# Two layers of graph attention: another form for the attention of the last quad but one, with its carries, additions and normalisations on other engines

## What was changed

For three graphs of quad LAST-1 attention changes from the form by tokens to that by features, as the fourth has it already. All four are transposed on VectorE into the buffers that the steps before use, and are carried: graphs 0 and 1 by SyncE, 2 and 3 by ScalarE. In the earlier steps of the second layer, too, the carries of graphs 2 and 3 are now issued by ScalarE, behind its exponentials. The residual additions of quad LAST-1 go from VectorE to GpSimd. The normalisation (x - mean) * rstd of seven of the last eight graphs goes to ScalarE, as x * rstd + shift, with shift = -mean * rstd made on GpSimd; VectorE keeps the last graph's. VectorE's work of the last step is put in another order (for step LAST the blocks of graph 3 of quad LAST-1 are transposed before the residuals of graphs 2 and 3), the last step's stores are all issued by SyncE, the loads of the last quad's residuals are issued one step earlier, and the turned probabilities of graph 1 of the last quad get a tile of their own (turned_last). The diff, without the declarations (turned_last, shift, and the semaphores shift_set and last_ln_set):

```diff
@@ -258,11 +263,11 @@
-            return a == LAST or a == LAST - 1 and b < TOKENS_FIRST
+            return a == LAST
-            return QB * (a - G) + b - (TOKENS_FIRST if a == LAST - 1 else 0)
+            return QB * (a - G) + b
@@ -277,11 +282,8 @@
-        def blocks1(a, b):
-            if a == LAST - 1:
-                return v_first[a % 2][:]
+        def blocks1(b):
             return (x1_turned + [bo_row[:], bv1_row[:]])[b]
@@ -291,7 +293,7 @@
             if a == LAST and b == 1:
-                return x1_turned_pair[:].rearrange("p i d -> p (i d)").rearrange("p (n k) -> p n k", n=BLK)
+                return turned_last[:].rearrange("p (n k) -> p n k", n=BLK)
             if b < 2:
@@ -300,8 +302,20 @@
         def store_y(eng, a, b):
-            eng.wait_ge(ln_set, QB * a + b + 1)
+            if a == LAST and b == QB - 1:
+                eng.wait_ge(last_ln_set, 1)
+            else:
+                eng.wait_ge(ln_set, QB * a + b + 1)
             eng.dma_start(out[a - G, b], res_of(a, b)).then_inc(y_out[b], 16)
+        def carry_attention(eng, a, b):
+            need(eng, sum_set, QB * a + b - 3)
+            eng.wait_ge(at1_blocks_set, blocks_before(a, b) + 1)
+            for n in range(BLK):
+                eng.dma_start(attention_turned(b)[:, n].rearrange("p c f -> p (c f)"),
+                              blocks1(b)[n * SQ:(n + 1) * SQ].rearrange("p (n k) -> p n k", n=BLK)
+                              ).then_inc(at1_in[b], 16)
@@ -358,16 +372,6 @@
                     sp.dma_start(prob_t[b][:, n], turned_of(a, b)[n * SQ:(n + 1) * SQ]).then_inc(prob_t_in[b], 16)
-            def carry_attention(a, b):
-                need(sp, sum_set, QB * a + b - 3)
-                sp.wait_ge(at1_blocks_set, blocks_before(a, b) + 1)
-                for n in range(BLK):
-                    sp.dma_start(attention_turned(b)[:, n].rearrange("p c f -> p (c f)"),
-                                 blocks1(a, b)[n * SQ:(n + 1) * SQ].rearrange("p (n k) -> p n k", n=BLK)
-                                 ).then_inc(at1_in[b], 16)
@@ -398,9 +402,11 @@
                     finished(f, 3)
-                    if a < LAST:
+                    for b in range(QB):
+                        load_res(a, b)
+                    if s == LAST - 1:
                         for b in range(QB):
-                            load_res(a, b)
+                            load_res(LAST, b)
@@ -414,29 +420,24 @@
                 if s == LAST:
-                    for b in range(QB):
-                        load_res(LAST, b)
+                    carry_attention(sp, a, 0)
                     turn_probs(LAST, 0)
+                    carry_attention(sp, a, 1)
                     turn_probs(LAST, 1)
-                    carry_attention(a, 3)
                     turn_probs(LAST, 2)
                     turn_probs(LAST, 3)
-                    store_y(sp, a, 1)
-                    store_y(sp, a, 3)
-                    store_y(sp, LAST, 1)
-                    store_y(sp, LAST, 3)
+                    for q in range(a, LAST + 1):
+                        for b in range(QB):
+                            store_y(sp, q, b)
                     return
                 if la == 1:
-                    carry_attention(a, 0)
-                    carry_attention(a, 1)
+                    carry_attention(sp, a, 0)
+                    carry_attention(sp, a, 1)
                 turn_probs(s, 0)
-                if la == 1:
-                    carry_attention(a, 2)
-                    carry_attention(a, 3)
                 turn_probs(s, 1)
@@ -690,13 +691,13 @@
                 pe.wait_ge(masked_set, masked + 3)
-                attend_tokens(a, 0)
+                attend(a, 0)
                 pe.wait_ge(masked_set, masked + 4)
-                attend_tokens(a, 1)
+                attend(a, 1)
                 values(a, 2)
                 pe.wait_ge(masked_set, masked + 5)
-                attend_tokens(a, 2)
+                attend(a, 2)
                 pe.wait_ge(masked_set, masked + 6)
@@ -710,8 +711,7 @@
                 pe.wait_ge(v_set, QB * LAST + 1)
-                pe.wait_ge(sum_set, QB * a + TOKENS_FIRST)
-                pe.wait_ge(at1_blocks_set, blocks_before(a, QB - 1) + 1)
+                pe.wait_ge(at1_blocks_set, blocks_before(a, 2) + 1)
                 last_values(0)
@@ -774,6 +774,18 @@
                     last.then_inc(exp_set, 1)
+            def last_values_out(i):
+                cols = slice(i * D // 2, (i + 1) * D // 2)
+                act.wait_ge(v_done, V_LAST + i + 1)
+                need(act, att_done, QB * (LAST - 1) + QB)
+                act.activation(v_of(LAST, QB - 1)[:, cols], ring[HALF_VALUES[i]][:, cols], ACT.Copy
+                               ).then_inc(v_set, 1)
+            def normalise_rows(a, b):
+                act.wait_ge(shift_set, QB * (a - LAST + 1) + b + 1)
+                act.activation(res_of(a, b), res_of(a, b), ACT.Identity, bias=shift[b], scale=rstd[b]
+                               ).then_inc(ln_set, 1)
@@ -808,6 +820,9 @@
                     values_out(s, 3)
+                if la == 1:
+                    carry_attention(act, a, 2)
+                    carry_attention(act, a, 3)
                 if s == G - 1:
@@ -833,24 +848,24 @@
                 exps(LAST, 1)
-                exps(LAST, 2)
+                exps(LAST, 2, [0])
                 values_out(a, 2)
-                exps(LAST, 3, [0])
+                exps(LAST, 2, [1])
                 values_out(a, 3)
-                exps(LAST, 3, [1])
+                exps(LAST, 3)
                 values_out(LAST, 0)
+                carry_attention(act, a, 2)
+                carry_attention(act, a, 3)
                 values_out(LAST, 1)
+                normalise_rows(a, 0)
                 values_out(LAST, 2)
-                for i in range(2):
-                    cols = slice(i * D // 2, (i + 1) * D // 2)
-                    act.wait_ge(v_done, V_LAST + i + 1)
-                    need(act, att_done, QB * (LAST - 1) + QB)
-                    act.activation(v_of(LAST, QB - 1)[:, cols], ring[HALF_VALUES[i]][:, cols], ACT.Copy
-                                   ).then_inc(v_set, 1)
-                store_y(act, a, 0)
-                store_y(act, a, 2)
-                store_y(act, LAST, 0)
-                store_y(act, LAST, 2)
+                normalise_rows(a, 1)
+                normalise_rows(a, 2)
+                normalise_rows(a, 3)
+                last_values_out(0)
+                last_values_out(1)
+                for b in range(QB - 1):
+                    normalise_rows(LAST, b)
@@ -941,10 +956,7 @@
                     dve.wait_ge(turned_set, 2 * (QB * a + b) - 2)
-                elif a == LAST and b == 1:
-                    dve.wait_ge(at1_in[0], 64 * (LAST - 1 - G))
-                    dve.wait_ge(at1_in[1], 64 * (LAST - 1 - G))
-                else:
+                elif a < LAST or b == 0:
                     need(dve, att_done, QB * (a - 1) + b + 2)
@@ -967,7 +979,7 @@
-                if G < a < LAST - 1:
+                if a > G:
                     dve.wait_ge(at1_in[b], 64 * (a - G))
@@ -975,7 +987,7 @@
                     dve.wait_ge(x1_bias_set, FIRST_LAYER)
-                dve.transpose(blocks1(a, b).rearrange("p (n c f) -> p c n f", n=BLK, c=NC),
+                dve.transpose(blocks1(b).rearrange("p (n c f) -> p c n f", n=BLK, c=NC),
                               ring[att_bank(a, b)][:].rearrange("p (c q n) -> p c n q", c=NC, n=BLK)
@@ -987,10 +999,7 @@
                 dve.wait_ge(att_done, QB * a + b + 1)
-                if a == LAST:
-                    dve.wait_ge(last_x_in[b], 16)
-                else:
-                    dve.wait_ge(x_in[b], 16 * (a + 1))
+                dve.wait_ge(last_x_in[b], 16)
                 dve.tensor_tensor(res_of(a, b), ring[att_bank(a, b)][:], res_of(a, b), ALU.add).then_inc(sum_set, 1)
@@ -999,6 +1008,8 @@
                 dve.wait_ge(stats_set, done)
+                if a == LAST:
+                    dve.wait_ge(ln_set, done - QB)
                 dve.bn_aggr(mean_var[b], stats[b]).then_inc(mean_set, 1)
@@ -1015,6 +1026,7 @@
                 dve.wait_ge(stats_set, V_LAST + 2)
+                dve.wait_ge(ln_set, QB * LAST)
                 dve.bn_aggr(mean_var[b], last_stats[:]).then_inc(mean_set, 1)
@@ -1023,7 +1035,8 @@
                 dve.tensor_scalar(res_of(a, b), res_of(a, b), mean_var[b][:, 0:1], rstd[b],
-                                  ALU.subtract, ALU.mult).then_inc(ln_set, 1)
+                                  ALU.subtract, ALU.mult
+                                  ).then_inc(last_ln_set if a == LAST else ln_set, 1)
@@ -1034,10 +1047,10 @@
                     residual0(f, b)
-                elif not by_tokens(f, b):
+                elif by_tokens(f, b):
+                    residual_tokens(f, b)
+                else:
                     residual1(f, b)
-                else:
```

(70 more changed lines are left out.)

## The program it belongs to

```python
def _layernorm(x, axis=-1, eps=1e-5):
    m = jnp.mean(x, axis=axis, keepdims=True)
    v = jnp.var(x, axis=axis, keepdims=True)
    return (x - m) / jnp.sqrt(v + eps)
...
def _L1_gnn_ref(x, adj, Wq, bq, Wk, bk, Wv, bv):
    H, HD = (8, 64)
    b, n, _ = x.shape
    q = (x @ Wq + bq).reshape(b, n, H, HD)
    k = (x @ Wk + bk).reshape(b, n, H, HD)
    v = (x @ Wv + bv).reshape(b, n, H, HD)
    scores = jnp.einsum('bihd,bjhd->bhij', q, k) / jnp.sqrt(jnp.float32(HD))
    mask = jnp.where(adj == 0, jnp.float32(-1000000000.0), jnp.float32(0.0))
    scores = scores + mask[None, None, :, :]
    weights = jax.nn.softmax(scores, axis=-1)
    out = jnp.einsum('bhij,bjhd->bihd', weights, v)
    return out.reshape(b, n, H * HD)
...
    x = _layernorm(x + _L0_gnn_ref(x, adj, ...), axis=-1)   # ends with out @ Wo + bo
    x = _layernorm(x + _L1_gnn_ref(x, adj, ...), axis=-1)
```

## Baseline

| what | value |
|---|---|
| time, median of 3 | 396.04 us |
| profiled execution | 395.82 us, span 394.0 us (core 3, the slowest; the others 391.2 to 393.5) |
| TensorE matmul busy | 382.7 us, 97% of the span |
| VectorE, ScalarE, GpSimd busy | 256.3, 201.1, 171.1 us |
| granted TensorE clock, mean over the span | 0.988 (core 3) |
| granted TensorE clock, 350 to 360 us / 380 to 394 us | 0.86 / 0.91 |
| GpSimd addition of the out bias, 128x512 (L1170) | 1281 ns, mean of 16 |
| GpSimd inverse deviation, 128x1 (L1183) | 633 ns, mean of 32 |
| last VectorE instruction ends | 391.5 us |

### Its profile

How to read it: one execution, slowest core, us unless ns; L and a number is a source line. 1 busy time by engine, 2 the same in 40 slices (tenths; PEclk the granted TensorE clock), 3 DMA queues, 4 the chain that set the end, 5 groups by cost and what they waited for, 6 DMA issues and landing times.

```text
span 394.0 us, 7548 instructions; the slowest of 8 cores (391.2 to 394.0 us)
## 1 busy us (share of the span) xinstructions
PE 382.7 (97%) x2538; PEld 324.6 (82%) x2538; DVE 256.3 (65%) x901; ACT 201.1 (51%) x644; POOL 171.1 (43%) x163
## 2 busy tenths in 40 slices
PE   6999999999999999999999999999999999988994
PEld 5988878888888888888888898888988898877884
DVE  2663934476932949509479685880789269939985
ACT  3645962592333942329934287042684269348310
POOL 1150258163655438535208637761166205404521
PEclk9899999999999999999999999999999999998998
DMA  7999556122667134688624674567445833576664
GB/s 198 269 354 287 120 123 176 40 54 55 155 167 214 21 88 119 158 218 255 124 91 108 166 201 117 111 168 183 128 100 115 228 94 71 133 192 146 214 185 160
DMA packets 53463, 60.15 MB, mean 153 GB/s; under 512 B 6272, under 2 KB 37760, under 8 KB 53376
## 3 DMA queue, kind: packets, MB, share of 16 engines
q1 hardware_dynamic: 52320, 58.36, 57.1%
q10 hardware_dynamic: 1104, 1.31, 0.9%
HBM read 27.93 MB, written 15.73 MB: 111 GB/s over the span
## 4 chain that ended last, share of the span: by engine, by line
PE 79%; issue 5%; SPq 5%; DVE 4%; DMA 2%; ACT 2%; POOL 2%; POOLq 0%; DVEq 0%
PE ring L511 37%; PE ring L520 29%; PE ring L547 6%; PE ring L558 5%; SPq L368 3%; SPq L360 2%; PE ring L489 2%; DMA x_raw<-x_feat 2%; ACT prob L773 2%; DVE prob L930 2%; POOL norm L1183 1%; DMA prob_t<-prob_t 1%; POOL prob L1175 1%; DVE x_turned L951 0%; DVE norm L1000 0%
## 5 line engine op out<-in xcount | busy, mean ns | idle before, releaser
L1175 POOL TENSOR_TENSOR prob<-prob,inv_sum 128x512 f32<-128x512 f32 x64 | 66.8, 1069 | 99.9 <-DVE inv_sum L938 99.9
L930 DVE CUSTOM_DVE_ANT_0 prob<-ring,mask 128x128 f32<-128x128 f32 x256 | 55.3, 286 | 83.6 <-PE ring L547 81.4
L773 ACT ACTIVATE prob<-prob,neg_max 128x128 f32<-128x128 f32 x256 | 99.0, 394 | 12.1 <-DVE neg_max L930 12.1
L753 ACT ACTIVATE k_full<-ring,bk_col 128x512 f32<-128x512 f32 x32 | 37.9, 1214 | 64.3 <-PE ring L511 64.3
L1165 POOL TENSOR_TENSOR xt_lo<-x_raw,xt_hi 128x512 fp32r<-128x512 f32 x30 | 42.0, 1418 | 26.3 <-DVE xt_hi L888 26.3
L759 ACT ACTIVATE q_full<-ring,bq_col 128x512 f32<-128x512 f32 x32 | 22.1, 689 | 60.7 <-PE ring L511 60.7
L511 PE MATMUL ring<-xt_hi,w_hi_q 128*128 128x512 f32 x128 | 50.2, 392 | 0.0
L511 PE MATMUL ring<-xt_lo,w_hi_q 128*128 128x512 f32 x128 | 49.8, 389 | 0.0
L511 PE MATMUL ring<-xt_hi,w_lo_q 128*128 128x512 f32 x128 | 49.8, 389 | 0.0
L773 ACT ACTIVATION_READ_ACCUMULATOR prob<-prob,neg_max 128x1 f32 x256 | 49.6, 194 | 0.0
L520 PE MATMUL ring<-w_hi_v,xt_hi 128*128 128x512 f32 x124 | 49.6, 400 | 0.0
(11 more groups left out here) (98 smaller groups left out, 687.6 us busy)
## 6 DMA issues: line engine op xcount, KB each, us to landing
x_raw<-x_feat SPq DMA_DIRECT2D x32, 256.0 KB, 6.9
prob_t<-prob SPq DMA_DIRECT2D x64, 128.0 KB, 2.7
prob_t<-prob_t SPq DMA_DIRECT2D x60, 128.0 KB, 2.7
x_res<-x_tok SPq DMA_DIRECT2D x28, 256.0 KB, 5.1
x_feat<-x_turned SPq DMA_DIRECT2D x64, 64.0 KB, 2.1
x_tok<-x_res SPq DMA_DIRECT2D x16, 256.0 KB, 2.3
out<-x_res SPq DMA_DIRECT2D x10, 256.0 KB, 3.1
prob<-w_q SPq DMA_DIRECT2D x2, 512.0 KB, 7.6
```

Of the source, the lines that this page charges most:

```text
L753: act.activation(key_columns(m), key_bank_view(s, m), ACT.Identity, bias=bk_col[layer_of(s)][:, m:m + 1]).then_inc(k_set, 1)
L773: last = act.activation(prob[b][:, i, n, :], prob[b][:, i, n, :], ACT.Exp, bias=neg_max[b][:, i, n:n + 1], scale=-1.0, accum_out=row_sum[b ...
L930: last = dve.tensor_tensor_reduce(prob[b][:, i, n, :], score_bank(b, i)[:, n, :], mask[layer][:], -SCALE, BIG, ALU.add, ALU.min, neg_max[b ...
L1175: pool.tensor_tensor(prob[b][:, i], prob[b][:, i], inv_sum[b][:, i, :].unsqueeze(2).to_broadcast([P, NC, NODES]), ALU.mult).then_inc(norm_ ...
```

## Expected

TensorE was taken to bound the kernel nearly to its end, the new end to hang on GpSimd. TensorE's 2.2 and 3.3 us give some 5.5 us, about 2 us at the end: most likely 393.9 us, range 391.2 to 396.9.

## Timing with the edit

Change in run time: -0.88%.

The changed kernel takes 392.04 us (median), the kernel before 395.77 us in the same comparison: the ratio is 0.9912, 95% interval 0.9897 to 0.9926, so 3.5 us faster by the ratio. Two executions ran in a slower state, with one die at a lower granted clock, one of the kernel before (447.0 us) and one of the last experiment's kernel (447.7 us): the medians still count them, the ratios don't. The profiled execution of the changed kernel took 391.93 us, with a span of 390.1 us on its slowest core (core 1; the others 388.0 to 389.7 us).

The account below looks back on a forecast made before the run.

Parts of the forecast that it names:

- VectorE's stop: Before graph 1's masking: SyncE's two carries delay graph 3's probabilities; moving them removes about 2.2 us of TensorE's wait.
- ScalarE to be idle: In the steps before the last: ScalarE idles while TensorE forms keys, so it can take the 3.47 and 2.43 us carries.
- The 3.3 us of the feature form: Attention of quad LAST-1 on TensorE: three graphs change from 2.16 to 1.05 us each, 3 x 1.1 = 3.3 us.
- 5.5 us earlier: TensorE's last matmuls: could be reached some 5.5 us earlier, from the shorter wait and the feature form.
- the end would not get all of it: Kernel's end: of TensorE's 5.5 us only about 2 us come off, as the new end hangs on GpSimd.
- the size of the GpSimd stage: GpSimd after the last probabilities: four additions, two inverse deviations, two shifts; 5.1 + 2.4 to 3.2 us, 380 with hand-overs.
- last probabilities: GpSimd near the end: finished at 372.9 us before the change, estimated at 370.7 us after it.
- A shift: GpSimd, ahead of the fourth sum: two shifts, each priced by the inverse deviations at 0.6 to 0.8 us.
- the allowance for hand-overs: Before the fourth sum: hand-overs move it from about 378.2 to 379.5 us to 380 us.
- everything from the fourth sum on: VectorE's end: one set of statistics (about 1.0 us) and three starts (about 1.7 each), from 380 to 386.1 us.
- The value copies behind the fourth normalisation: ScalarE near the end: last two value copies held back to about 383 us, delaying last attention, otherwise there by 385.
- The feared slower end: GpSimd's permuted-view additions take 2 us, small operations 1 us, TensorE stalls too: end 1.5 us later than before, 397.5 us.

Follow-up runs that it names:

- the last experiment's kernel: Against the changed kernel, ScalarE issues the last step's carry of graph 2 ahead of the value copy of the last quad's graph 0; 391.28 us, ratio 0.9860.

## Review

### Why the direction was right and the size too small

**The main cause of the gain.** The prediction said that VectorE's stop, and behind it TensorE's 2.5 us wait, came from two carries that SyncE issued ahead of the turned probabilities. That was right. Moving only these issues to ScalarE in the unchanged kernel gave 1.9 us (ratio 0.9951), and moving them back in the changed kernel took 2.2 us away again (0.9967 against 0.9912), the first good to some 0.7 us, the second to about 1 us. About 2 of the 3.5 us are thus the relief of one DMA queue. The profile names no releaser for VectorE's stop, but SyncE's queue shows it: 3.47 and 2.43 us of issues ahead of the turned probabilities of graph 1, which must land before graph 2's are issued, and graph 3's, for which VectorE waits, come behind those and two stores. With the carries on SyncE graph 3's issues began 0.6 us (unchanged kernel) and 0.7 us (changed kernel) ahead of the last step's first scores, with them on ScalarE 1.8 and 2.6 us ahead (medians of the eight cores). The prediction took ScalarE to be idle then, but it was copying keys. Its first key copy came behind the carries' issues instead (3.30 us of them), and TensorE did not wait for it on any core. The Trainium skill, DMA: Bandwidth & Descriptors, section "Rules for kernel authors", says that spreading DMAs over issuing engines brings no bandwidth and only saves sequencer issue time. The runs agree: with the carries alone moved the kernel moved the same 60.15 MB at the same mean of 153 GB/s, and was 1.9 us faster.

**The clock.** The prediction counted only the wait. Behind it the granted clock fell to 0.50 of 2.4 GHz, the level of 1.2 GHz, on four of the eight cores of the kernel before, the three slowest among them. From the first scores to the last attention, without the wait, two of these four cores took 34.9 and 35.1 us, the other two 34.5 and 34.3, and the four at full clock 34.3. In the changed kernel it was 1.00 on every core from 348 to 364 us. The wait alone doesn't bring the fall: with the carries back on SyncE in the changed kernel cores waited 1.2 to 2.5 us at 1.00. What does was not tried. So some tenths of the gain on the slow cores may be the clock's.

**The 3.3 us of the feature form.** It was said that three graphs change from 2.16 to 1.05 us each, and that TensorE reaches its last matmuls 5.5 us earlier. The durations held: a graph now takes 1.04 to 1.09 us, and the last attention begins at 381.83 instead of 386.76 us on the slowest cores, on cores whose last scores began at 350.00 and 349.73 us: 5.2 us. But neighbouring matmuls overlap, so a duration is not what a graph costs TensorE. From its start to the start of what follows, a graph took 1.98 us by tokens (366.00 to 367.98). By features graph 0 takes 0.93 us (354.02 to 354.95), and graphs 2 and 3 together 2.21 us (361.59 to 363.80). Three graphs are thus worth about 3 us, not 3.3. Between kernels whose carries are issued alike the last attention came 3.0 us earlier (36.1 to 33.1 us behind the first scores, carries on SyncE) and 2.7 us earlier (34.6 to 31.9, carries on ScalarE).

**That the end would not get all of it.** This held too. From the scores to the last attention the median core gained 4.2 us (36.1 to 31.9), from the scores to the last graph's addition 3.1 us (37.4 to 34.3). The last step's own changes are worth 1.5 us in time beyond the 1.9 us of the carries, and 1.3 us with the carries left on SyncE.

**The step that failed is the size of the GpSimd stage.** The prediction had the new end hang on GpSimd: last probabilities, then four additions, two inverse deviations and two shifts before the fourth sum, and then VectorE's last starts. It put the last probabilities at 370.7 us, the fourth sum at 380 and the last graph's addition at 386.1, 2 us earlier than before. Measured on the slowest core: 369.58, 377.95 and 384.26 us, 3.8 us earlier. Four terms were wrong. The probabilities were ready 1.1 us sooner than estimated: ScalarE, whose exponentials and value copies were reordered too, ended its last exponential at 365.72 us (368.24 before). A shift was priced like an inverse deviation, 0.6 to 0.8 us: it takes 0.27 us, and the inverse deviations there 0.55 us, so two of each are 1.64 us against 2.4 to 3.2. The sum itself slipped: 370.7 + 5.1 + 3.2 is 379.0 us, not 379.5, so that 1.0 to 1.8 us were left for hand-overs up to 380, where 0.2 us were measured. And a wait was left out that went the other way: the fourth addition stood 1.47 us for a carry. It was luck that the allowance for hand-overs was about as long as this wait. Addition (1.28 us) and everything from the fourth sum on (6.3 us measured, 6.1 forecast) were priced right.

**What really held the end.** The prediction blamed GpSimd's additions and the order of ScalarE's copies. With the additions at 0.69 us each on VectorE the time changed by 0.4 us, inside its interval, and 0.9 us by the traces. The fourth still waited for the same carry on most cores. With the carry of graph 2 issued one copy earlier on ScalarE the kernel took 0.9860 of the time before instead of 0.9912, the waits for the carry were gone and TensorE set the end again. So what held the end was the landing of ScalarE's two carries, whose issue followed a value copy that waited 1.14 us for TensorE, with GpSimd's addition behind them. The value copies behind the fourth normalisation, feared for 383 us, began at 380.84 and 381.94 us, the second after 0.74 us of waiting for TensorE, and cost little.

**The feared slower end** needed GpSimd's additions over permuted views to take 2 us and its small operations 1 us. They took 1.28 us, and 0.27 and 0.55 us. It also feared that TensorE would stall for the value copy of graph 2, held back on ScalarE by a normalisation. Little of this came: TensorE waited 0.2 us for a value copy on the slowest core and 0.5 us at most on any.

**What stays open.** The median core's last scores began 0.8 us earlier in the changed kernel's profile (348.3 against 349.1 us). In the four other kernels this median lies between 348.5 and 349.5 us, whether the carries of the earlier steps are on ScalarE or on SyncE, so it is not put down to the change. It is one execution of each kernel. The new tile for turned probabilities, the earlier residual loads and the normalisations on ScalarE were not tried one by one.

### What to carry to other kernels

A stop for which the profile names no releaser can be a DMA that was issued late, as here: read the issuing queue's own timeline and look for unrelated transfers in front of it, then move those to an engine that can spare the time. The unrelated transfers may stand several issues ahead, if one of these must land before the next is issued. When work is moved off the limiting engine, ask which hand-over is the last to arrive at the new limit, and put that transfer's issue ahead of anything on its engine that waits for something else. Whether the old limit still holds can be read from one gap: here 1.30 us between last attention and last addition wherever TensorE set the end.

### What the runs showed of the hardware

- Four issues of a carry mostly take 2.43 to 2.45 us on SyncE when it issues alone, though 3.47 us occurs (one of the four took 1.62). While ScalarE and SyncE issued at the same time, ScalarE's four took 3.07 and 3.81 us and SyncE's eight for the last turned probabilities 6.46 us, which took 4.99 us before. The second queue was no free doubling.
- On GpSimd a multiplication of 128x1 by two scalars takes 0.27 us, the power of 128x1 0.55 us in the changed kernel's last step. Before the change the power took 0.78 and 0.95 us there.
- After TensorE's 2.5 us wait the granted clock of that 10 us stretch (350 to 360 us) was 0.86 of the full 2.4 GHz. But the wait alone doesn't decide it: in the kernel before, four cores with waits of 1.3 to 2.5 us fell to 0.83 to 0.86 and four with waits of 1.3 to 1.5 us stayed at 1.00, and with the carries back on SyncE in the changed kernel no core fell, at waits of 1.2 to 2.5 us.
